# The first token-row gathers of four expert layers, issued in groups of two pairs

### What does this kernel compute?

```python
x = x + 0.5 * _L0_ffn_ref(_layernorm(x), Wg, W1, W2)              # expert layer, top 1, hidden 256
x = x + _L0_attn_ref(_layernorm(x), ...)
x = x + 0.5 * _L0_ffn_ref(_layernorm(x), Wg, W1, W2)              # expert layer, top 1, hidden 256
x = x + 0.5 * _L1_ffn_ref(_layernorm(x), Wr, W1, b1, W2, b2)      # expert layer, top 2, hidden 512
x = x + _L1_attn_ref(_layernorm(x), ...)
x = x + 0.5 * _L1_ffn_ref(_layernorm(x), Wr, W1, b1, W2, b2)      # expert layer, top 2, hidden 512
```

### Which lines change?

Ahead of pairs 2, 4, 6 and 8 of every expert layer GpSimd also waits until both gathers of the pair just before (1, 3, 5, 7) have landed. Pairs 0 to 7 are so issued two pairs at a time; from pair 9 on nothing differs.

```diff
@@ moe_pool
             for t in range(s["pairs"]):
                 if t >= AHEAD:
                     pool.wait_ge(*s.at("turned", t - AHEAD + 1))
+                if 0 < t <= BODY and t % 2 == 0:
+                    pool.wait_ge(gathered[t - 1], GATHERED[t - 1][s["index"]] + 32)
                 for j in range(tiles_of(s["K"], t)):
                     tile = 2 * t + j
                     nc.gpsimd.indirect_dma_start(
```

### What does the profiler show before the change?

One profiled execution on the slowest core, in us unless ns is written; L12 is line 12 of the kernel. 1 busy time (PEld: TensorE's weight loads), 2 busy tenths in 40 slices (PEclk: granted clock), 3 DMA queues, 4 the chain that ended last, 5 costly groups with the idle time before them and its releaser, 6 DMA issues.

```text
span 1193.4 us, 20825 instructions
## 1 busy us (share of the span) xinstructions
PE 672.9 (56%) x5982; PEld 544.7 (46%) x5983; DVE 770.9 (65%) x2446; ACT 490.5 (41%) x1027; POOL 546.3 (46%) x530
## 2 busy tenths in 40 slices
PE   4205841467746118804359999177776459999000
PEld 4204630246646016604348998034444348998000
DVE  7686665668786875545655666489967656666222
ACT  4401321444426003304317888166564318887000
POOL 2205736135450017345037787676101137772675
PEclk9999985679975558965559999588788559999555
DMA  9401321000002003312102334111000003334222
GB/s 295 130 0 45 92 53 42 16 1 0 0 3 71 0 7 83 70 50 65 44 24 82 86 84 63 53 51 43 23 10 18 26 23 82 86 89 63 68 77 70
DMA packets 82018, 65.29 MB, mean 55 GB/s; under 512 B 10634, under 2 KB 73610, under 8 KB 81954
## 3 DMA queue, kind: packets, MB, share of 16 engines
q1 hardware_dynamic: 68226, 36.49, 10.5%
q0 software_dynamic: 13728, 28.02, 10.3%
HBM read 38.52 MB, written 25.95 MB: 54 GB/s over the span
## 4 chain that ended last, share of the span: by engine, by line
PE 41%; DVE 25%; issue 10%; POOL 9%; DMA 8%; ACT 7%; DVEq 0%; POOLq 0%; ACTq 0%
POOL rt L1127 7%; DMA rt<-y_moe,slot_i 6%; PE bank L684 5%; PE bank L705 5%; PE bank L686 4%; PE bank L685 4%; PE bank L708 4%; PE bank L706 4%; DVE rt L865 3%; PE bank L668 2%; POOL turned L1105 1%; ACT xn L484 1%; PE bank L472 1%; DVE stats L352 1%; PE bank L663 1%
## 5 line engine op out<-in xcount | busy, mean ns | idle before, releaser
L1105 POOL DMA_INDIRECT turned<-xrows_moe,token x234 | 257.8, 1102 | 300.2 <-DVE token L956 227.7
L1127 POOL DMA_INDIRECT rt<-y_moe,slot_i x192 | 185.0, 964 | 154.6 <-DMA y_moe<-arena 60.8
L986 DVE TENSOR_TENSOR turned<-turned 128x1024 bf16<-128x1024 f32 (+1 forms) x118 | 125.3, 1062 | 70.3 <-ACT turned L771 65.9
L767 ACT ACTIVATE turned<-bank,b1T 128x256 f32<-128x256 f32 x312 | 122.4, 475 | 89.5 <-PE bank L686 88.0
L1034 DVE SCALAR_TENSOR_TENSOR x<-rt,small,x 128x128 f32<-128x128 f32 x192 | 64.2, 352 | 128.4 <-DMA rt<-y_moe,slot_i 127.9
L705 PE MATMUL bank<-w2h,turned 128*128 x780 | 138.7, 221 | 1.5 <-issue 0.6
L706 PE MATMUL bank<-w2h,turned 128*128 x780 | 138.5, 220 | 0.0
L684 PE MATMUL bank<-rt,w1h 128*128 128x256 bf16 (+1 forms) x468 | 125.7, 269 | 13.9 <-issue 7.5
L685 PE MATMUL bank<-rt,w1h 128*128 128x256 bf16 (+1 forms) x468 | 124.6, 267 | 0.0
L686 PE MATMUL bank<-rt,w1l 128*128 128x256 bf16 (+1 forms) x468 | 124.3, 266 | 0.0
L708 PE MATMUL bank<-w2l,turned 128*128 x780 | 121.1, 220 | 0.0
(11 more groups left out here) (308 smaller groups left out, 1731.3 us busy)
## 6 DMA issues: line engine op xcount, KB each, us to landing
y_moe<-arena SPq DMA_DIRECT2D x118, 128.0 KB
xrows_moe<-xn SPq DMA_DIRECT2D x8, 512.0 KB, 3.6
turned<-xrows_moe,token POOLq DMA_INDIRECT x234
rt<-y_moe,slot_i POOLq DMA_INDIRECT x192, 2.5
x<-in_x SPq DMA_DIRECT2D x4, 512.0 KB, 5.8
arena<-in_w SPq DMA_DIRECT2D x1, 2048.0 KB, 9.4
xn<-in_w SPq DMA_DIRECT2D x8, 256.0 KB, 4.4
xrows_moe<-arena SPq DMA_DIRECT2D x4, 512.0 KB, 3.2
```

The lines of the kernel that those rows point to most:

```text
L767: last = nc.scalar.activation(s["h32"][:, k % 2, o], bank[1 + 2 * (k % 2) + u // 2][:, W * (u % 2):W * (u % 2) + W], ACT.Gelu, bias=b1T[:, ...
L986: nc.vector.tensor_tensor(s["hl16"][:, k % 4], s["h32"][:, r], s["hh"][:, k % 4], ALU.subtract)\
L1105: nc.gpsimd.indirect_dma_start(out=s["xs"][:, 2 * (t % BODY) + j], out_offset=None, in_=s["xdram"], in_offset=bass.IndirectOffsetOnAxis(ap ...
L1127: nc.gpsimd.indirect_dma_start(out=ytok[:, at % TOK], out_offset=None, in_=s["ydram"], in_offset=bass.IndirectOffsetOnAxis(ap=slot_i[:, k, ...
```

### How fast was the old version?

| what | value |
|---|---|
| median of three runs (lowest to highest) | 1194.97 us (1192.9 to 1199.05) |
| the profiled execution: its time, its span | 1195.22 us, 1193.4 us |
| mean granted TensorE clock | 0.775 of full speed |
| busy: PE / VectorE / ScalarE / GpSimd | 672.9 / 770.9 / 490.5 / 546.3 us |
| row gathers (L1105): count, busy | 234, 257.8 us |
| first and last start of a gather in the first expert layer | 97.0 and 147.0 us |

### What was expected?

The prediction took TensorE's slack against GpSimd's later gathers as what counts: 2 x 4 + 2 x 1.3 = 10.6 us, less some 2.5, makes 8 us more, so 1203 us, range 1196 to 1211 us.

### What happened to the run time?

The kernel now needs 1.8% more time.

| | before | after |
|---|---|---|
| median (lowest to highest), 10 runs each | 1192.49 us (1188.44 to 1199.05) | 1213.74 us (1207.04 to 1219.27) |
| ratio of after to before | | 1.0175, 95% interval 1.0145 to 1.0206 |
| the profiled execution: its time, its span | 1195.22 us, 1193.4 us | 1207.66 us, 1205.8 us |
| mean granted TensorE clock | 0.775 | 0.776 |

The change makes the kernel 21 us slower. The forecast was 1203 us, with 1196 to 1211 us as the range, so the measured median lies above it.

The account below looks back on a forecast made before the run.

Parts of the forecast that it names:

- 10.6 us that stay: Delay left after TensorE's slack at pair 8: two layers of each kind, 2 x 4 + 2 x 1.3 us.
- The slack: TensorE's spare time at the transpose of pair 8: 2.6 us in the first layer, 5.3 in the last.
- the step that took off 2.5 us: Some 2.5 us off the sum, an estimate, as other TensorE waits in the same pairs absorb part of the delay.
- the cost of a wait: Each GpSimd wait costs 1.3 to 2.0 us, so the gathers of pair 8 come 5.2 to 8 us later.
- The 1.6 us from issue to landing: Time until a gather lands after its issue, read at the second gather of pair 1: 1.6 us.
- GpSimd's waking: Time added to each wait on GpSimd, beside 1.6 us less the 0.3 us gap; no size of its own given.
- what stays in the top-2 layers: Delay left at pair 8 of the last layer after 5.3 us of slack: 0 to 2.7 us.
- finds its lead again: From pair 9 on GpSimd issues at its old pace and regains its lead; time TensorE lost isn't won back.
- The rival: Fewer gathers in flight land sooner, each layer gains about 1 us: 1191 us; chance of faster by over 0.5% 0.08.

Follow-up runs that it names:

- the one with one semaphore: The changed kernel with all four waits, but the gathers of pairs 4, 6 and 8 wait for the landing alone: 1211.58 us.
- the three others: The changed kernel, 1213.74 us, and it with only the waits ahead of pairs 2 and 4, 1204.0 us, or only those ahead of 6 and 8, 1200.84 us.

### Why was the prediction right in direction and wrong in size?

**The main cause.** The change makes GpSimd, the only engine that issues these gathers, stand idle until its last gather has landed, four times in each of four layers. The 16 waits took 38.0 us of idle time where 0.30 us each was usual, 2.1 us net each, and made the last gather of pair 8 come 7.8 to 8.8 us later. TensorE had some slack at that pair, time for which the rows had already lain there when it transposed them: 2.2 to 2.3 us in the top-1 layers and 5.3 to 6.8 us in the top-2 layers. The rest pushed it, and the four layers' pairs took 5.6, 5.9, 3.8 and 4.1 us longer, 19.4 us of the 21 measured. With as many waits, each set on the gathers of one pair earlier, all but one of which had landed when GpSimd asked, the kernel took 1195.7 us, beside 1193.2 for the kernel before.

**Right: where the change acts and what it does.** The prediction said that GpSimd's pace (2.5 us a pair) and the time to landing no longer overlap at four points of each layer, that the lateness less TensorE's slack is what counts, and that later pairs don't win it back. All of it is in the trace: transposes of pair 8 began 0.04 to 0.05 us after the landing, and the pace from pair 10 on, 3.04 to 3.08 us a pair, was that of the kernel before.

**Where the size was lost.** The prediction added up 10.6 us that stay, 4 in each top-1 layer and 1.3 in each top-2 layer, and took off 2.5; the pairs of the four layers took 19.4 us more. Of the 11.3 us between, 7.3 are the price of a wait: the last gathers of pair 8 were 33.7 us late in all, and the middle of the predicted 5.2 to 8 us a layer makes 26.4. The 2.5 us taken off are the next part, and what TensorE lost between pairs 8 and 10 is 2.4. The slack went the other way by 0.8 us (16.6 us in all, for 15.8).

**Wrong: the step that took off 2.5 us.** The reason given for it was that other waits of TensorE would absorb a part of the delay. Nothing was absorbed beyond the slack already counted: in the first layer GpSimd was 7.80 us late, the slack 2.31, and the transpose 5.44 us late. What TensorE can absorb is its slack, and that had been counted once already.

**Mis-sized: the cost of a wait.** It was put at 1.3 to 2.0 us net, so 5.2 to 8 us a layer; it measured 2.1 us, so 7.8 to 8.8. The 1.6 us from issue to landing was read at one gather. In the kernel before the same time, at pairs 0 to 11 of the four layers, runs from 1.46 to 2.87 us, and the 16 landings that were waited for took 1.76 us on average. For GpSimd's waking the range left 0 to 0.7 us and the sum took its middle; from landing to start it took 0.73 us at the 12 gathers with two semaphores and 0.26 us at the 4 with one, 0.62 on average. So 1.76 + 0.62 - 0.30 = 2.1 us.

**Mis-sized: what stays in the top-2 layers.** The slack of 5.3 us at pair 8 was right for the last layer, and 0 to 2.7 us were to stay; 3.8 and 4.1 stayed. In the last layer it is the price of the waits: 8.8 us of lateness less 5.3 leave 3.5. The third layer had more slack, 6.8 us, and lost as much again behind pair 8. The transpose of pair 8 in the third layer was 2.0 us late, but that of pair 10 was 3.9 us late. GpSimd came out of its last wait with no lead, and there its gathers, two of the next six 1.4 and 1.6 us long instead of 0.95, and a landing of 2.5 us at pair 9 held TensorE again. At pair 10 the rows had lain there for 1.6 us, so what made its transpose another 0.8 us later is open. That GpSimd "finds its lead again" is true, but later than the prediction took it.

**The rival**, by which fewer gathers in flight would land sooner and make the kernel faster (1191 us), is not seen: issue to landing took 1.44 to 2.63 us after, 1.46 to 2.87 us before.

The Trainium skill, in "DMA: Bandwidth & Descriptors", section "Rules for kernel authors", says to issue a DMA early and to wait on its semaphore late, so that its fixed cost is overlapped; the runs agree, since four waits a layer cost 21 us when set on the pair just issued and nothing measurable when set on the pair before it. The Trainium skill also says, in "Perfetto Trace Analysis", section "Identifying Dependency Chains", that an instruction waiting on multiple engines may have a semaphore instruction inserted ahead of it; the chain of the changed kernel shows one (L1104), with 0.70 us behind it.

### What carries over to other kernels?

A wait for a landing on the engine that issues the gathers costs that engine the whole landing time and its own restart, 2.1 us net here, even where no consumer is ready. Leave it to the consumer, as the kernel before does, or ask for a transfer that is one group older. Price such a change by two numbers for each transfer: how much later it is issued, and how long after its landing it was used before; the difference is the loss, and slack already counted there must not be taken off again. Take the landing time from many transfers, not from one, and look two or three transfers beyond the last delayed one before calling the lead restored.

### What was not expected of the hardware?

- GpSimd restarts 0.26 us after the awaited landing where the gather has one semaphore to wait for, and 0.73 to 0.74 us after it where it has a second one as well, though that was met before; the figures repeat to 0.02 us in every kernel here that waits so. Where both are met when GpSimd asks, the gap stays at the usual 0.30 us.
- The time from the end of a gather's instruction to its landing is not one number. At pairs 0 to 11 it is at most 1.7 us in somewhat over half of the cases (28 to 33 of 48), and its longest is 2.63 to 3.19 us, by kernel, with the same 128 rows.
- The stretch ahead of the first expert layer's gathers has two lengths in these traces: the token list was complete at 96.1, 96.1 and 95.9 us in the kernel before, the one waiting on landed pairs and the one with one semaphore, and at 90.7, 90.6 and 90.4 us in the three others, though nothing that was edited runs so early. The difference arises between 24 and 32 us, in the layer norm on VectorE. There three instructions that elsewhere take 0.17 us each took 1.8 to 1.9, 1.8 and 3.9 us in the first three traces; in the others only the last of them was long, with 1.7 to 1.9 us. Why is open, and with one trace of each kernel it can't be told whether it goes with the kernel or with the execution. One profiled span against another can so mislead by 5 us, a quarter of this result; the layers' own stretches don't.
